# Scores moved between the two parts of a graph mixing, with the vector and scalar queues reordered around them

## The edit

The graph phases' exponentials count on a semaphore of their own, `graph_exps`; before, they and the attention's shared `exps`, so that in `to_gcn` the wait of TensorE for `exps` of `F` covered the attention's second exponential too. In `gcn`, `c_score(F)` stands between the two mixing parts. VectorE's queue there takes the maximum of the scores first, puts `c_gather` and `c_nat` in turns, adds `x` of the half `t` = 1 one body later, and moves the weights' low parts. In `att1` and `to_gcn` ScalarE copies the turned probabilities (`a_keep_p(g, 0)`) ahead of the second exponential, and the maximum `a_top` of the last attention group's second half moves from the body of group 10 into `to_gcn`, behind `c_top`. No arithmetic is added or removed.

```diff
@@ -248,7 +248,7 @@
                  "sides_made sides_joined top_scaled attended diagonal attended_kept context context_whole "
                  "context_stats context_moments weight_sums weight_squares context_variance context_root context_sigma "
                  "inverse context_shift context_normed context_scaled context_affine h_turned scores_sided wrapped "
-                 "first_sides diag_sums top").split()
+                 "first_sides diag_sums top graph_exps").split()
         sems = {n: sem(n) for n in names}
         counts = {n: Steps() for n in names}
         x_loaded = [sem(f"x_loaded_{p}") for p in range(NG)]
@@ -272,17 +272,17 @@
 
         def steps_of(ph):
             kind = ph["kind"]
-            used = "h_turned h_high h_low projected rows_kept scores exps " + {
-                "gnn": "h_relu turned_kept sides_made scores_sided sides_joined attended_kept context "
+            used = "h_turned h_high h_low projected rows_kept scores " + {
+                "gnn": "exps h_relu turned_kept sides_made scores_sided sides_joined attended_kept context "
                     "context_stats context_moments weight_sums context_root context_sigma inverse "
                     "context_shift context_normed ",
-                "gcn": "h_relu wrapped first_sides top_scaled top attended diagonal exp_sums diag_sums "
+                "gcn": "graph_exps h_relu wrapped first_sides top_scaled top attended diagonal exp_sums diag_sums "
                     "probs_turned attended_kept context context_whole context_stats context_moments "
                     "weight_sums weight_squares context_variance context_root context_shift "
                     "context_normed ",
-                "att1": "turned_kept biased row_max shifted sum_inverse probs_turned probs_kept mixed "
+                "att1": "exps turned_kept biased row_max shifted sum_inverse probs_turned probs_kept mixed "
                     "heads_out x_added masked bias_made ",
-                "att3": "turned_kept biased row_max row_absmax shifted exp_sums inverse sum_inverse weighed "
+                "att3": "exps turned_kept biased row_max row_absmax shifted exp_sums inverse sum_inverse weighed "
                     "probs_turned probs_kept mixed heads_out heads_low out_product x_biased x_added ",
             }[kind]
             used += "" if ph["norm"] else "row_stats row_moments row_variance row_rsqrt row_shift row_normed "
@@ -513,7 +513,7 @@
 
                 if F.i == 3 * NG:
                     pool.wait_ge(adj_in, 32)
-                pool.wait_ge(*step("exps", F, T - 1))
+                pool.wait_ge(*step("graph_exps", F, T - 1))
                 pool.wait_ge(*step("probs_turned", F + -1, 0))
                 pool.wait_ge(*step("exp_sums", F + -1, 0))
                 nc.gpsimd.tensor_tensor(dm[:], es[:], adj_n[:, F.p], ALU.mult).then_inc(sems["attended"], 1)
@@ -694,7 +694,7 @@
                 if t == 0:
                     pe.wait_ge(*step("turned_kept", F, 2 * C - 1))
                     if F.lead:
-                        for name in ("scores_sided", "exps", "attended_kept"):
+                        for name in ("scores_sided", "exps", "graph_exps", "attended_kept"):
                             pe.wait_ge(*phase_end(name, F.n))
                     else:
                         pe.wait_ge(*step("probs_kept", F + -1, 2 * T - 1))
@@ -900,10 +900,10 @@
 
             def gcn(g, F, X):
                 c_mix(g, 0)
+                c_score(F)
                 c_mix(g, 1)
                 project(F, 0)
                 project(F, 1)
-                c_score(F)
                 project(F, 2)
                 project(F, 3)
                 turn_all(F)
@@ -934,7 +934,7 @@
                 project(F, 1)
                 c_score(F)
                 project(F, 2)
-                pe.wait_ge(*step("exps", F, T - 1))
+                pe.wait_ge(*step("graph_exps", F, T - 1))
                 a_turn_p(g, 0)
                 project(F, 3)
                 a_mix(g, 0)
@@ -1069,7 +1069,7 @@
                 act.wait_ge(*step("weight_sums", F + -2, 0))
                 for t in range(T):
                     nc.scalar.activation(es[:, t], psum[:, SCORE, t * S:(t + 1) * S], ACT.Exp, scale=1.0 / TEMPER,
-                                         bias=nms4[:, F.par, t:t + 1], accum_out=esum4[:, F.par, t:t + 1]).then_inc(sems["exps"], 1)
+                                         bias=nms4[:, F.par, t:t + 1], accum_out=esum4[:, F.par, t:t + 1]).then_inc(sems["graph_exps"], 1)
 
             def wrap_graph(F):
 
@@ -1093,9 +1093,9 @@
 
             def att1(g, F, X):
                 a_keep(F, 0, 1)
+                a_keep_p(g, 0)
                 a_exps(g, 1)
                 a_keep(F, 2, 3)
-                a_keep_p(g, 0)
                 normed(X, 0, 1)
                 a_keep(F, 4, 5)
                 a_keep_p(g, 1)
@@ -1157,11 +1157,10 @@
 
             def to_gcn(g, F, X):
                 c_exps(F)
+                wrap_graph(F)
+                a_keep_p(g, 0)
                 a_exps(g, 1)
-                wrap_graph(F)
-                normed(X, 0)
-                a_keep_p(g, 0)
-                normed(X, 1)
+                normed(X, 0, 1)
                 a_keep_p(g, 1)
                 turned(F)
                 split_w_hi(g.i)
@@ -1510,7 +1509,7 @@
                 nc.vector.tensor_reduce(nmax4[:], psum[:, SCORE, 0:T * S].rearrange("p (t k) -> p t k", k=S), AX.X,
                                         ALU.max, negate=True).then_inc(sems["top"], 1)
                 dve.wait_ge(*step("top", F, 0))
-                dve.wait_ge(*step("exps", F + -2, T - 1))
+                dve.wait_ge(*step("graph_exps", F + -2, T - 1))
                 nc.vector.tensor_scalar(nms4[:, F.par], nmax4[:], 1.0 / TEMPER, None, ALU.mult).then_inc(sems["top_scaled"], 1)
 
             def c_sums(F):
@@ -1560,7 +1559,8 @@
                 a_nat(F, 1)
                 a_keep_o(g, 1)
                 a_biased(F, 1)
-                a_top(F, 1)
+                if X.att:
+                    a_top(F, 1)
 
             def first_att3(g, F, X):
                 a_sums(g, 1)
@@ -1615,18 +1615,22 @@
                 a_add_x(g, 1)
 
             def gcn(g, F, X):
-                c_nat(F, 0)
                 if not ahead(g + -1):
                     stats_of(X)
-                c_nat(F, 1)
-                if not ahead(g + -1):
-                    shift_of(X)
                 c_top(F)
+                shift_of(g + 2)
                 c_gather(g, 0)
-                c_gather(g, 1)
-                if ahead(g + -1):
+                c_nat(F, 0)
+                if g.second and not g.lead:
+                    add_x(g + -1, 1)
+                    c_nat(F, 1)
+                    c_gather(g, 1)
+                else:
+                    c_gather(g, 1)
+                    c_nat(F, 1)
+                c_nat(F, 2)
+                if g.second:
                     split_w_lo(g.i - 1)
-                c_nat(F, 2)
                 c_variance(g)
                 c_nat(F, 3)
                 c_scale(g)
@@ -1636,14 +1640,12 @@
                 c_nat(F, 4)
                 split_h(F, 1, 2)
                 c_nat(F, 5)
-                add_x(g, 0)
-                if ahead(g):
-                    stats_of(g + 3)
+                if g.second:
+                    add_x(g, 0)
+                    if ahead(g):
+                        stats_of(g + 3)
                 else:
                     split_w_lo(g.i)
-                add_x(g, 1)
-                if ahead(g):
-                    shift_of(g + 3)
 
             def to_att(g, F, X):
                 if g.kind == "gnn":
@@ -1655,6 +1657,8 @@
                     n_scale(g)
                     split_w_lo(g.i - 1)
                 else:
+                    add_x(g + -1, 1)
+                    shift_of(X)
                     c_gather(g, 0)
                     c_gather(g, 1)
                     split_w_lo(g.i - 1)
@@ -1677,11 +1681,12 @@
             def to_gcn(g, F, X):
                 c_nat(F, 0)
                 c_top(F)
+                a_top(g, 1)
                 c_nat(F, 1)
                 stats_of(X)
+                c_nat(F, 2)
                 shift_of(X)
                 split_w_lo(g.i - 1)
-                c_nat(F, 2)
                 a_keep_o(g, 0)
                 c_nat(F, 3)
                 split_h(F, 0, 1, 2)
```

## The computation

```python
h = relu(layernorm(x)); x = x + L0(h, adj)   # two graph-attention layers with left and right weights
h = relu(layernorm(x)); x = x + L1(h, adj)   # 12-head attention, masked by adj, bias beta*adj
h = relu(layernorm(x)); x = x + L2(h, adj)   # two layers of the following
h = relu(layernorm(x)); x = x + L3(h, adj)   # 12-head attention, adj as bias, output projection

def layer(h):                                # L2, twice
    a = softmax(h @ h.T / sqrt(384))
    attn = a * adj; attn = attn / (attn.sum(-1) + 1e-10)
    ctx = (attn * upper) @ (h @ wl.T + bl) + diag(attn) * (h @ ws.T + bs) + (attn * lower) @ (h @ wr.T + br)
    return relu(layernorm(ctx) * g + beta)
```

## Where the time went without the edit

| what | value |
|---|---|
| time, median of 3 runs | 387.44 us (387.22 to 387.86) |
| profiled execution, its own time | 387.31 us |
| its span, slowest core | 385.5 us (all cores 384.3 to 385.5) |
| PE (TensorE matmul) busy | 364.9 us, 95% |
| DVE (VectorE) busy | 278.4 us, 72% |
| ACT (ScalarE) busy | 175.6 us, 46% |
| POOL (GpSimd) busy | 127.4 us, 33% |
| core 2, 138 to 176 us (mostly `att1`): PE busy of 38.00 | 37.00 us |
| core 2, 176 to 192 us (`to_gcn`): PE busy of 16.00 | 14.08 us |
| core 2, 192 to 242 us: PE busy of 50.00 | 49.47 us |
| core 2, 242 to 300 us: PE busy of 58.00, DVE busy | 56.31 us, 48.89 us |

### Profiler output for the unedited kernel

The page is one execution under the profiler, slowest core; times in us unless marked ns, Lnnn a source line. Parts: engine busy times, 40 slices in busy tenths (PEclk is TensorE's granted clock), DMA queues, the critical chain, the costliest instruction groups (busy, mean ns, idle before and its releaser), DMA issues. The chain is left out here.

```text
span 385.5 us, 9544 instructions; the slowest of 8 cores (384.3 to 385.5 us)
## 1 busy us (share of the span) xinstructions
PE 364.9 (95%) x3758; PEld 326.5 (85%) x3758; DVE 278.4 (72%) x701; ACT 175.6 (46%) x410; POOL 127.4 (33%) x152
## 2 busy tenths in 40 slices
PE   8999999999999999998999999999999798898976
PEld 8889998989898899987787898897788797897875
DVE  4864634445867877969768866679988999576683
ACT  3535744574545457272524624442544362343231
POOL 2120122144453624324411110115534655524240
PEclk9999999999999999999999999999999999999989
DMA  7997501200111001010102011002000000101002
GB/s 195 243 175 202 193 9 54 63 1 4 61 61 53 14 3 40 24 63 1 63 2 62 3 63 61 2 3 61 2 1 3 2 3 2 43 3 43 2 0 83
DMA packets 9404, 18.90 MB, mean 49 GB/s; under 512 B 1936, under 2 KB 6544, under 8 KB 9360
## 3 DMA queue, kind: packets, MB, share of 16 engines
q1 hardware_dynamic: 9072, 18.04, 16.5%
q10 hardware_dynamic: 288, 0.26, 0.3%
HBM read 16.72 MB, written 1.57 MB: 47 GB/s over the span
## 5 line engine op out<-in xcount | busy, mean ns | idle before, releaser
L657 PE MATMUL psum<-h_hi,w_hi 128*128 128x256 f32 x288 | 84.6, 294 | 4.2 <-DVE x_all L1453 3.2
L660 PE MATMUL psum<-w_hi,h_hi 128*128 128x384 f32 x240 | 85.9, 359 | 1.8 <-DVE turned_or_lin L1464 1.2
L657 PE MATMUL psum<-h_hi,w_lo 128*128 128x256 f32 x288 | 81.5, 285 | 0.0
L657 PE MATMUL psum<-h_lo,w_hi 128*128 128x256 f32 x288 | 81.5, 285 | 0.0
L660 PE MATMUL psum<-w_lo,h_hi 128*128 128x384 f32 x240 | 80.4, 336 | 0.0
L660 PE MATMUL psum<-w_hi,h_lo 128*128 128x384 f32 x240 | 80.2, 336 | 0.0
L657 PEld LDWEIGHTS psum<-h_hi,w_hi 128*128 128x128 f32 x288 | 55.6, 193 | 12.2 <-issue 7.0
L657 PEld LDWEIGHTS psum<-h_lo,w_hi 128*128 128x128 f32 x288 | 55.5, 193 | 0.1
L657 PEld LDWEIGHTS psum<-h_hi,w_lo 128*128 128x128 f32 x288 | 55.4, 193 | 0.0
L660 PEld LDWEIGHTS psum<-w_hi,h_hi 128*128 128x128 f32 x240 | 45.0, 188 | 9.6 <-issue 5.8
L660 PEld LDWEIGHTS psum<-w_hi,h_lo 128*128 128x128 f32 x240 | 45.1, 188 | 0.0
(11 more groups left out here) (129 smaller groups left out, 694.5 us busy)
## 6 DMA issues: line engine op xcount, KB each, us to landing
w_raw<-w_all SPq DMA_DIRECT2D x16, 576.0 KB, 4.3
rows_all<-v_all SPq DMA_DIRECT2D x15, 192.0 KB, 8.5
w_raw<-w_all SPq DMA_DIRECT2D x9, 192.0 KB, 8.5
out<-x_all SPq DMA_DIRECT2D x8, 192.0 KB, 1.9
x_all<-x_in SPq DMA_DIRECT2D x3, 384.0 KB, 10.8
adjq<-adjs SPq DMA_DIRECT2D x1, 256.0 KB, 6.7
adjt<-adjs SPq DMA_DIRECT2D x1, 256.0 KB, 8.3
adj_n<-adjs SPq DMA_DIRECT2D x1, 256.0 KB, 8.1
```

Source lines behind the costliest of these rows:

```text
L657: mm = nc.tensor.matmul(dst, w[:, s_, c, o * P:(o + 1) * P], h[:, c, 0:GT], start=(k == 0), stop=(k == 3 * C - 1))
L660: mm = nc.tensor.matmul(dst, h[:, c, row:row + P], w[:, s_, c], start=(k == 0), stop=(k == 3 * C - 1))
```

## Forecast, written ahead of the run

TensorE was taken to bound the kernel, busy for 364.9 of 385.5 us. Terms of 2.0 + 1.3 + 1.3 + 0.7 = 5.3 us, less 0.5 for later waits, gave 4.8 and 382.6 us, range 380.9 to 385.2.

## Measured

Change in run time: -1.5%.

The changed kernel takes 381.55 us, median of 4 runs (381.41 to 382.15), against 387.56 us before (387.22 to 387.86, 4 runs). The ratio is 0.985, with a 95% interval of 0.983 to 0.987: 6.0 us less.

A forecast was written before the change was run, and what follows sets the result against it.

The forecast's parts named there:

- The copy of the turned probabilities in the first attention: Three `att1` bodies: putting the copy ahead of the exponential on ScalarE gives back nearly all of TensorE's wait, 1.3 us.
- The change from attention to graph: In `to_gcn`: waits for the copy, the exponential and a bank read late make 2.0 us, of which 1.3 is won.
- The first term: Seven `gcn` bodies: scores between the mixing parts cover the drain, 0.16 to 0.41 us a body, 2.0 us taken.
- The second term: Second graph phase: earlier scores give VectorE 0.9 us more before the first bank is needed; 0.7 of about 1.0 won.
- The prediction's opposite case: Seven bodies: VectorE reads banks behind `c_gather` and `add_x`, TensorE waits about 1 us in each, 389.5 us; slower 0.06.
- the 0.5 us taken off for later waits: Whole kernel: 0.5 us of the 5.3 us sum is absorbed by later waits, leaving 4.8 us.

## Afterwards

### Why the prediction was right, and where its steps were not

The measured 381.55 us lies inside the forecast 380.9 to 385.2, 1.1 us below the 382.6 named. The main cause is the one named: TensorE bounds this kernel, and the change took idle time out of its queue. From the middle of the first attention (`att1`) to the last group's mixing in the graph phases, TensorE's queue became 5.7 us shorter on all eight cores, within 0.2 us, of 6.0 us measured. It splits into three parts.

**The copy of the turned probabilities in the first attention: 1.3 us forecast, 1.4 us found.** With ScalarE's old order put back there alone, TensorE waited 1.3 us in three places again, and the stretch from the first turn of probabilities to the first graph mixing was 1.4 us longer. The timed difference was larger, 2.1 us; 0.7 us of it is not explained.

**The change from attention to graph: 1.3 us forecast, 2.0 us found.** The prediction took 2.0 us of waits and gave 0.7 back, since the second maximum now stands ahead of the statistics for the next transposes. That term was sized too large: the transposes waited 0.25 us, and the profile names no releaser. The separate semaphore alone changed nothing (387.68 us, first mixing at 192.35 us against 192.32). The exponential that it let TensorE pass still stood ahead of the wrapped rows on ScalarE, and the copy stood behind the first half of the normalisation, which waited 1.16 us for VectorE. With ScalarE's new order as well the first mixing came 1.4 us earlier and the time fell to 385.96 us (387.76 for the kernel before timed along with it). Whether that order needs the semaphore was not tried. About 0.6 us is left for VectorE's new order there, the second maximum put behind the first bank's read (TensorE's wait of 0.6 us for that bank is gone); that is a difference between runs (first turn to first mixing 59.1 us with semaphore and ScalarE's order, 58.5 us with all of the change but ScalarE's order in the first attention), not a run of its own.

**The graph phases: 2.7 us forecast, in two terms, 2.3 us found, by another division.** The first term put the scores between the two mixing parts at 0.16 to 0.41 us a body and took 0.29. A body in which nothing else waits fell from 13.65 to 13.27 us, 0.38, at the upper end: the gap did not come back ahead of the second part, which starts 0.85 us after the scores just as a projection had. By the starts of rows, 0.16 of it is the drain between the two mixing parts (0.58 to 0.42 us), and about 0.2 the scores' old place: standing between two projections, they made two steps from one matmul's start to the next 0.27 and 0.28 us long, which are 0.17 inside a projection. The Trainium skill (Perfetto Trace Analysis, section Tensor Engine Instruction) says that the profiler's end of a matmul is an estimate and that its semaphore is raised once PSUM has acknowledged the bytes. By that rule, a part that waits for the one before starts later than one that only follows it, and the trace agrees: 0.58 us from the last mixing row to the second part when it waited, 0.42 us to the scores when they did not.

That full 0.38 came in only three of the seven bodies when the scores were moved alone; with the whole change five bodies take 13.26 to 13.31 us.

The second term was wrong in its reason. It said that scores ahead of the projections give VectorE 0.9 us more for its bank reads, as if the move helped by itself. In the kernel before, the scores stood right ahead of the third projection, which takes the bank of the first; they were the time in which VectorE read that bank. Moved alone, they made two of these waits longer (0.27 to 0.66 us and 0.37 to 0.52 us) and left the maximum of the scores late, behind the first two banks' reads, so that the two bodies with statistics became 0.14 to 0.16 us longer than before. The move alone brought 0.9 us (386.76 us; 0.7 between the first and last mixing), not the 2.7 that seven bodies of 0.38 make. The other 1.6 us of this part is VectorE's new order: with it put back and all else kept the kernel took 383.29 us, 1.7 us more than changed.

The waits for VectorE's bank reads in the second graph phase, of which the prediction hoped for 0.7 us, did go, 1.4 us of them. But the last of the seven bodies waits 1.45 us for the first bank, whose read stands behind the sum into `x`, the statistics, the maximum and the gather. The second body, behind a weight split and the statistics, has the same lateness in small and is 0.5 us longer than its neighbours. Both causes are read from VectorE's rows, not tried apart. These two hold the graph phases below what they might give. The waits that went (1.4 us) and the lateness that came (1.45 and 0.5) nearly cancel. The prediction foresaw neither size, so it is partly luck that the sum of this part lies so near the forecast.

The prediction's opposite case, about 1 us of waiting in each body because a bank is read behind the gather, did not come about, and over the seven bodies its direction was wrong: the gather uses time in which VectorE would only wait for the first projection. With the bank read ahead of the gather, VectorE stood idle for 1.48 us, the second bank was read late, four of the seven bodies became 0.57 us longer than in the changed kernel while the other three changed by less than 0.1, and the time was 384.65 us. In the last body the exchange did cut the wait from 1.45 to 0.41 us, but the next projection then waited 0.30 and the body was no shorter. The Trainium skill (PSUM — Partial Sum Buffer, section Engine vs sequencer instructions) calls VectorE's queue strictly first in, first out; the trace agrees, as the gather, whose mixing was done, stood behind the bank read.

Last, the 0.5 us taken off for later waits was not needed: the last mixing is 5.8 us earlier and the time 6.0 us less.

### What to carry to other kernels

When work of the bounding engine is moved, ask what it covered where it stood: it may have been the time in which another engine emptied a buffer. A short independent piece put between two dependent ones hid their drain here, but the helper engine's queue had to follow, and in that queue work whose inputs were ready belonged ahead of work that had to wait. Here a semaphore that waited for too much gave nothing back by itself while the queue behind it had the same order.

### What the runs showed that was not expected

The order of two VectorE steps of 0.5 to 1.1 us, the gather and the bank read, was worth 3.1 us of time, 2.4 of it between the first and the last of the graph mixings, more than the wait it was meant to remove (1.45 us). A separate semaphore removed a wait of 0.66 us entirely, and the first mixing moved by 0.03 us.
